# Twenty merged attention steps, codes masked into the weights, and work moved between engines, in an adaLN transformer block

## The diff under test

- The eight attention steps of a group become five: key pairs 1 and 7, 2 and 6, and 3 and 5 share a step (480 columns per head each), pair 0 (496) and pair 4 (240) stand alone. The matmuls stay the same; one exponential covers a whole step of a head. The cut is done per pair, as before.
- The rows of the next group's maxima go through a bank of the late maxima instead of the output bank of the attention, and are placed in a group's last step.
- The gate and up codes are masked by VectorE straight into the weight tile as 16-bit words; GpSimd's multiply is gone, and its factor of 2^14 goes into the scales once. Nine instead of six pieces are decoded before attention.
- Late modulation sums: GpSimd multiplies and ScalarE sums, instead of one VectorE operation for each of 16 tiles.
- The low half of the down weights (11 pieces) goes from VectorE to GpSimd.
- The maxima units lie in slightly other slots of the projection stage, and the loads of the packed pieces are interleaved with the last chunk's stores.

```diff
-    PAIRS_K = ST // 2
-    ORDER = [m for b in range(PAIRS_K // 2) for m in (b, PAIRS_K - 1 - b)]
-    STEPS = [(g, m) for g in range(NG) for m in ORDER]
+
+    BINS = [(0,), (4,), (1, 7), (2, 6), (3, 5)]
+    PLACES = len(BINS)
+    STEPS = [(g, ms) for g in range(NG) for ms in BINS]
+    PARTS_CUT = [sum(len(ms) for _, ms in STEPS[:u + 1]) for u in range(len(STEPS))]
     LAG = 2
     SLOTS = 3
-    ROWS_AT = LAG + 2
+    ROWS_AT = PLACES - 1
...
-    DECODED_EARLY = (0, 1, 1, 1, 1, 0, 1, 1)
-    DECODED = [(1, 0, 1, 0, 1, 0, 1, 0), (2, 0, 1, 0, 2, 0, 1, 1), (0, 1, 0, 1, 0, 1, 1, 1), (0, 1, 0, 1, 0, 1, 1, 1)]
+    DECODED_EARLY = (0, 1, 1, 1, 1, 2, 2, 1)
+    DECODED = [(1, 1, 1, 1, 1), (1, 1, 1, 1, 1), (1, 1, 1, 1, 1), (1, 1, 1, 0, 0)]
...
-    LATE_AT = {(2, 0): 0, (2, KT): 1, (3, 3): 2, (3, KT + 1): 3}
+    LATE_SUMMED_AT = {(2, 2): 0, (3, 0): 1, (3, 2): 2, (3, KT + 2): 3}
+    LATE_MODS_AT = {(2, KT): 0, (3, 2): 1, (3, KT): 2, (3, KT + 3): 3}
...
-            return y_ps[g % 2] if g else tp0
+            return mx0 if g else tp0
 
         def late_unit(u):
 
-            g, place = u // PAIRS_K, u % PAIRS_K
-            at = NBEFORE + (g + 2) * HG + place // 2
-            return MAX_ORDER[at:at + 1] if place % 2 == 0 else []
+            g, place = u // PLACES, u % PLACES
+            at = NBEFORE + (g + 2) * HG + place
+            return MAX_ORDER[at:at + 1] if place < HG else []
...
+        def seen_in(ms):
+            return sum(seen(m) for m in ms)
+
+        def part_of(ms, m, b):
+
+            first = seen_in(ms[:ms.index(m)]) + b * (R - 2 * m * RK)
+            return slice(first, first + R - (2 * m + b) * RK)
...
# GpSimd
-            def unpack(n):
-                pool.wait_ge(masked, n + 1)
-                k, p = n // GU_PIECES, n % GU_PIECES
-                nc.gpsimd.tensor_tensor(w_gu[:, k, p * PW:(p + 1) * PW], values_of(n, PW),
-                                        unit14[:, :].to_broadcast([P, PW]), ALU.mult).then_inc(decoded, 1)
...
+            def low_down(d):
+
+                pool.wait_ge(down_hi_done, d + 1)
+                nc.gpsimd.tensor_tensor(w_dn[:, d, 1, :], down_val[:, d % 2, :], w_dn[:, d, 0, :].bitcast(F32), ALU.subtract)\
+                  .then_inc(down_lo_done, 1)
...
+            def scale_late(n):
+                pool.wait_ge(late_loaded[n % 2], 16 * (n // 2 + 1))
+                for f in range(KT):
+                    nc.gpsimd.tensor_tensor(mod_late[n % 2][:, f, :], mod_late[n % 2][:, f, :], c_keep[:, :], ALU.mult)\
+                      .then_inc(late_scaled, 1)
...
+                    pool.wait_ge(silu_ready, 2)
+                    scale_late(0)
+                if e == 3:
+                    scale_late(1)
+                    scale_late(2)
+                if e == 4:
+                    scale_late(3)
+
             for u in range(len(STEPS)):
+                for n in PIECES_AT[u - 2] if u >= 2 else ():
+                    if n >= NGU:
+                        low_down(n - NGU)
...
# ScalarE
+            def sum_late(n, fs):
+
+                for f in fs:
+                    act.wait_ge(late_scaled, n * KT + f + 1)
+                    nc.scalar.activation(mod_late[n % 2][:, f, :], mod_late[n % 2][:, f, :], ACT.Copy,
+                                         accum_out=mods[:, MODS_LATE[n], f:f + 1]).then_inc(late_summed, 1)
...
-            for u, (g, m) in enumerate(STEPS):
-                place = u % PAIRS_K
+            for u, (g, ms) in enumerate(STEPS):
+                place = u % PLACES
                 for j in range(HG):
                     i = u * HG + j
                     act.wait_ge(sc_ready, i + 1)
                     if j == 0 and u >= SLOTS:
 
                         act.wait_ge(sums_done, u - SLOTS + 1)
-                    nc.scalar.activation(prob[:, u % SLOTS, j, 0:seen(m)], sc_ps[i % SB_BANKS][:, 0:seen(m)],
+                    nc.scalar.activation(prob[:, u % SLOTS, j, 0:seen_in(ms)], sc_ps[i % SB_BANKS][:, 0:seen_in(ms)],
                                          ACT.Exp, scale=HD ** -0.5).then_inc(prob_ready, 1)
                     if j == HG // 2 - 1:
 
-                        if place == ROWS_AT + 1 and g + 1 < NG:
+                        if place == ROWS_AT and g + 1 < NG:
...
# VectorE
-            def late_sum(n, f):
-                if f == 0:
-                    dve.wait_ge(late_loaded[n % 2], 16 * (n // 2 + 1))
-                modulation_sum(MODS_LATE[n], f, mod_late[n % 2], c_keep[:, :])
-
             def late_modulation(n):
+                dve.wait_ge(late_summed, (n + 1) * KT)
                 modulation(MODS_LATE[n])
-
-                dve.wait_ge(mods_ready, n + 3)
-                dve.sem_inc(late_used, 1)
...
-                nc.vector.tensor_scalar(words, words, 0x8E000000 - 2 ** 32, None, ALU.bitwise_and).then_inc(masked, 1)
+                if n < NGU:
+
+                    k, p = n // GU_PIECES, n % GU_PIECES
+                    if n in (0, NEARLY):
+                        dve.wait_ge(v_ready, ST if n else ST - TC)
+                    nc.vector.tensor_scalar(w_gu[:, k, p * PW:(p + 1) * PW].bitcast(I16),
+                                            words.bitcast(I16).rearrange("p (w h) -> p w h", h=2)[:, :, 1], 0x8E00 - 2 ** 16, None,
+                                            ALU.bitwise_and).then_inc(decoded, 1)
+                else:
+                    nc.vector.tensor_scalar(words, words, 0x8E000000 - 2 ** 32, None, ALU.bitwise_and).then_inc(masked, 1)
...
-                g, m = STEPS[u]
-                a = 2 * m * RK
+                g, ms = STEPS[u]
                 if u == 0:
                     dve.wait_ge(cap_placed, 1)
                 dve.wait_ge(prob_ready, HG * (u + 1))
-                blk = prob[:, u % SLOTS, :, 0:2 * (R - a)].rearrange("p j (b r) -> p j b r", b=2)[:, :, :, 0:RK]
                 cap = cap_ps[:, 0:RK].rearrange("p (j b r) -> p j b r", j=1, b=1).to_broadcast([P, HG, 2, RK])
-                nc.vector.tensor_tensor(blk, blk, cap, ALU.min).then_inc(prob_cut, 1)
-
-            for u, (g, m) in enumerate(STEPS):
-                place = u % PAIRS_K
-                if u:
-                    maxima(late_unit(u - 1))
-                else:
+                for m in ms:
+                    at0, w = part_of(ms, m, 0).start, R - 2 * m * RK
+                    blk = prob[:, u % SLOTS, :, at0:at0 + 2 * w].rearrange("p j (b r) -> p j b r", b=2)[:, :, :, 0:RK]
+                    nc.vector.tensor_tensor(blk, blk, cap, ALU.min).then_inc(prob_cut, 1)
...
# TensorE
-                if g > 1:
-                    pe.wait_ge(y_scaled, g - 1)
+                if g:
+                    pe.wait_ge(mx_free, unit[0])
...
-                    for b in range(2):
-                        kt = 2 * m + b
-                        last = nc.tensor.matmul(sc_ps[i % SB_BANKS][:, b * (R - a):b * (R - a) + R - a - b * RK],
-                                                k_st[0:STACK, h, kt * P:(kt + 1) * P], q_st[0:STACK, h, a + b * RK:R],
-                                                start=True, stop=True)
+                    for m in ms:
+                        for b in range(2):
+                            kt = 2 * m + b
+                            last = nc.tensor.matmul(sc_ps[i % SB_BANKS][:, part_of(ms, m, b)],
+                                                    k_st[0:STACK, h, kt * P:(kt + 1) * P], q_st[0:STACK, h, kt * RK:R],
+                                                    start=True, stop=True)
...
-                for b in range(2):
+                for m, b in [(m, b) for m in ms for b in range(2)]:
                     kt = 2 * m + b
-                    a = kt * RK
                     for j in range(HG):
                         h = g * HG + j
                         rows = slice(j * HD, (j + 1) * HD)
                         stat = v[:, kt, h * HD:(h + 1) * HD] if part == 0 else ones[:, 0:HD]
-                        last = nc.tensor.matmul(y_ps[g % 2][rows, part * R + a:(part + 1) * R], stat,
-                                                prob[:, u % SLOTS, j, b * (R - 2 * m * RK):seen(m) if b else R - a],
+                        last = nc.tensor.matmul(y_ps[g % 2][rows, part * R + kt * RK:(part + 1) * R], stat,
+                                                prob[:, u % SLOTS, j, part_of(ms, m, b)],
                                                 start=(place == 0 and b == 0 and part == 0),
-                                                stop=(place == PAIRS_K - 1 and b == 1 and part == 1),
+                                                stop=(place == PLACES - 1 and m == ms[-1] and b == 1 and part == 1),
```

More of the change, by code:

```diff
@@ L45 @@
 F32, F32R = mybir.dt.float32, mybir.dt.float32r
-F16, I32 = mybir.dt.float16, mybir.dt.int32
+F16, I32, I16 = mybir.dt.float16, mybir.dt.int32, mybir.dt.int16
 ALU = mybir.AluOpType
@@ L73, in adaln_rows @@
     UNITS_AT = {(2, 3): 4, (2, 4): 2, (2, 5): 2, (2, 6): 4, (2, 7): 4,
```

(72 more changed lines are left out.)

16 lines of the change are left out of this document (7 added, 9 removed).

## What the kernel has to compute

```python
mod = (silu(c) @ wmod).reshape(1, 6, 1, -1)          # c: 1x512, wmod: 512x3072
sa, ca, ga, sb, cb, gb = (mod[:, i] for i in range(6))
ga, gb = (sign(g) * max(abs(g), 0.25) for g in (ga, gb))
h = layernorm(x) * (1 + ca) + sa                     # x: 1x2048x512 fp32
x = x + ga * attention(h)                            # causal, 16 heads of 32, w_qkv, w_out, biases
h = layernorm(x) * (1 + cb) + sb
w_gu, w_down = fp4 tables * fp16 scales per group of 128   # 2816x512 and 512x1408, packed 8 to an int32
y = (silu(h @ w_gate.T) * (h @ w_up.T)) @ w_down.T
x = x + gb * y / rms(y)
```

## Baseline

| what | before |
|---|---|
| time, median of 3 (lowest to highest) | 283.04 us (281.89 to 284.72) |
| the profiled execution | 283.26 us, span 281.5 us on the slowest core |
| spans of the eight cores | 276.0 to 281.5 us |
| TensorE busy | 252.0 us (90%) |
| VectorE busy | 207.4 us (74%) |
| ScalarE busy | 163.4 us (58%) |
| GpSimd busy | 123.3 us (44%) |

### Profiler output for the unedited kernel

The page is one execution under the profiler, slowest core; times in us unless marked ns, Lnnn a source line. Parts: engine busy times, 40 slices in busy tenths (PEclk is TensorE's granted clock), DMA queues, the critical chain, the costliest instruction groups (busy, mean ns, idle before and its releaser), DMA issues.

```text
span 281.5 us, 6128 instructions; the slowest of 8 cores (276.0 to 281.5 us)
## 1 busy us (share of the span) xinstructions
PE 252.0 (90%) x2332; PEld 182.7 (65%) x2332; DVE 207.4 (74%) x436; ACT 163.4 (58%) x360; POOL 123.3 (44%) x122
## 2 busy tenths in 40 slices
PE   5699999995999989999999989879799895999991
PEld 3598789864666657666664557546565683678870
DVE  2769841656579989889869656999799877687754
ACT  5547697528511375243107576688888626787763
POOL 1052823861740019112203367587456403596760
PEclk9979999998899999999999798999999999799999
DMA  6999679587486663234671872434553100000001
GB/s 153 331 324 292 195 171 249 171 228 178 146 263 159 228 190 97 101 144 135 155 253 51 237 272 55 135 82 97 117 136 95 36 0 3 0 0 3 0 1 75
DMA packets 29295, 39.10 MB, mean 139 GB/s; under 512 B 2897, under 2 KB 18129, under 8 KB 29266
## 3 DMA queue, kind: packets, MB, share of 16 engines
q1 hardware_dynamic: 25136, 31.34, 38.3%
q10 hardware_dynamic: 4130, 7.37, 9.2%
HBM read 33.46 MB, written 5.24 MB: 138 GB/s over the span
## 4 chain that ended last, share of the span: by engine, by line
PE 46%; DVE 17%; ACT 11%; POOL 9%; DMA 8%; issue 7%; SPq 1%; POOLq 0%; ACTq 0%; DVEq 0%
PE bank L1277 16%; PE bank L1394 7%; DMA q_parts<-parts 5%; POOL gsum L578 5%; PE bank L1260 5%; PE banks_mx L1298 4%; ACT prob L774 4%; DVE banks_mx L965 2%; DMA xs<-in_x 2%; PE banks_tp L1218 2%; POOL w_lo_v L534 2%; DVE packed_sb L993 2%; PE banks_mx L1420 2%; DVE packed_sb L996 2%; DVE banks_tp L965 2%
## 5 line engine op out<-in xcount | busy, mean ns | idle before, releaser
L481 POOL TENSOR_TENSOR w_gu_sb<-packed_sb,unit 128x704 f16<-128x704 f16 x16 | 22.5, 1405 | 46.0 <-DVE packed_sb L996 46.0
L672 ACT COPY v<-bank 128x512 f32<-128x512 f32 x16 | 9.4, 588 | 34.3 <-PE bank L1277 34.3
L774 ACT ACTIVATE prob<-bank 128x496 f32<-128x496 f32 (+7 forms) x64 | 22.0, 401 | 11.9 <-PE bank L1370 11.7
L664 ACT ACTIVATE parts<-bank,bias_col 128x512 f16<-128x512 f32 (+1 forms) x20 | 12.9, 643 | 24.8 <-PE bank L1260 21.8
L520 POOL TENSOR_TENSOR ha_lo<-ht,ha_hi 128x512 fp32r<-128x512 f32 x10 | 12.8, 1287 | 31.8 <-ACT ha_hi L655 31.5
L951 DVE SCALAR_TENSOR_TENSOR parts<-bank,bias_col,parts 128x512 f16<-128x512 f32 (+1 forms) x20 | 13.8, 690 | 17.1 <-ACT parts L664 16.9
L1166 DVE SCALAR_TENSOR_TENSOR gu<-bank,sc,gu 128x256 f32<-128x256 f32 x44 | 19.8, 481 | 8.2 <-ACT gu L813 7.9
L970 DVE TENSOR_REDUCE max_part<-banks_mx 128x2 f32<-128x1024 f32 x14 | 17.1, 1223 | 10.4 <-PE banks_mx L1298 10.4
L1447 PE MATMUL bank<-h_hi,w_gu_sb 128*128 128x256 f16 x88 | 21.7, 287 | 2.8 <-POOL h_lo L569 1.3
L1394 PE MATMUL bank<-prob,v 128*32 128x256 f32 (+15 forms) x512 | 22.8, 296 | 1.0 <-DVE prob L1089 1.0
L813 ACT ACTIVATE gu<-bank,sc 128x256 f32<-128x256 f32 x44 | 19.2, 471 | 7.9 <-PE bank L1449 7.9
(11 more groups left out here) (180 smaller groups left out, 698.1 us busy)
## 6 DMA issues: line engine op xcount, KB each, us to landing
k_st<-k_parts SPq DMA_DIRECT2D x48, 128.0 KB, 3.2
packed_sb<-in_packed_gu SPq DMA_DIRECT2D x16, 352.0 KB, 4.5
k_parts<-parts SPq DMA_DIRECT2D x16, 256.0 KB, 4.1
mod_late<-in_wmod ACTq DMA_DIRECT2D x4, 1024.0 KB, 8.8
xs<-in_x ACTq DMA_DIRECT2D x3, 1024.0 KB, 10.8
packed_sb<-in_packed_dn SPq DMA_DIRECT2D x11, 256.0 KB, 3.2
w_stage<-in_w_qkv SPq DMA_DIRECT2D x2, 1024.0 KB, 13.9
mod_first<-in_wmod SPq DMA_DIRECT2D x3, 512.0 KB, 8.9
```

What stands on the lines that cost most here:

```text
L481: nc.gpsimd.tensor_tensor(w_gu[:, k, p * PW:(p + 1) * PW], values_of(n, PW), unit14[:, :].to_broadcast([P, PW]), ALU.mult).then_inc(decode ...
L774: nc.scalar.activation(prob[:, u % SLOTS, j, 0:seen(m)], sc_ps[i % SB_BANKS][:, 0:seen(m)], ACT.Exp, scale=HD ** -0.5).then_inc(prob_ready, 1)
```

## Forecast, written ahead of the run

Attention was taken as bound by TensorE waiting for ScalarE, with VectorE a second limit; projection by TensorE, VectorE close behind. 283.0 - 6.5 (attention) - 2.0 (projection) = 274.5 us, range 269 to 280.

## On the chip

The kernel now needs 1.1% less time.

The changed kernel takes 280.61 us (279.35 to 292.38, 14 runs) against 283.88 us for the kernel before (14 runs). The ratio is 0.9893, 95% interval 0.9861 to 0.9925: 1.1% faster, some 3 us. The forecast was 274.5 us with a range of 269 to 280. The highest times of both kernels are runs in which the cores of one die, sometimes of both, ran at a lower clock; the ratio leaves them out.

What follows compares the result with a forecast made beforehand.

Steps and rivals of the forecast that it cites:

- 2 us of stalls were to come back: Projection stage: taking the late sums from VectorE should return about 2 us of short stalls, with TensorE the limit.
- The adverse case: Projection: ScalarE stuck behind GpSimd's late products delays TensorE in two chunks, attention gains half: about 288 us; slower-by-over-1% chance 0.05.
- 6.5 us forecast: Attention stage: 6.5 of the 7.7 us that TensorE waits for exponentials would be won.
- The first step: Attention: TensorE loses its time to ScalarE, with waits for exponentials of 7.7 us; 48 of 128 exponentials are saved.
- only this idle time can go: Attention: score and value matmuls stay unchanged, so only TensorE's 7.7 us of waits for exponentials can shrink.
- 8.4 us at most, less because neighbours overlap: Attention: ScalarE's saving from 48 fewer exponentials at 0.176 us fixed cost each, as an upper bound.
- VectorE was to stop being a second limit: Attention: VectorE gives up 8.7 us of low halves and three decodes, so it no longer limits.
- eleven low halves of 793 ns: Attention: the low-half operations VectorE gives up, put at 8.7 us in all.
- about even: GpSimd's load: it drops one multiply and takes another, so little net change.
- The feed-forward stage was to keep its pace: Feed-forward stage, after attention: no change in time, with no term in the sum.

## Review

### Why the prediction was wrong

The direction was right and the size was not: 8.5 us were forecast, about 3 us came (280.6 us, ratio 0.989, outside the range of 269 to 280). The main cause of the measured outcome is one wait that the change put into the projection stage. On VectorE, the last late modulation stands ahead of two pairs of row maxima, and it needs the last late sum, which ScalarE does behind a copy that itself waits for TensorE. VectorE idles 5.4 us on every core, TensorE finds no free bank for 2.45 us, and on six of eight cores it then ran 3.4 to 6.8 us at the 1.2 GHz level, half its full clock. In the mean of the eight cores that is 2.45 us and half of 4.3 us, 4.6 us in all. Attention started at 154.4 us instead of 150.3. With that one modulation placed behind the maxima and nothing else changed, it started at 149.4 us and the kernel took 276.1 us, a ratio of 0.975 to the kernel before. With the late sums moved alone, in the kernel before, it got slower, 289.9 us, ratio 1.023.

Point by point:

- **Projection: 2 us of stalls were to come back, 4.1 us were lost.** This is the step that failed. "Taking the late sums from VectorE should return about 2 us of short stalls" counted VectorE's freed time and not the new hand-offs: from GpSimd to ScalarE to VectorE, each in order. Of the 2 us at most 0.8 were there: with the modulation in the better place, attention started at 149.4 us against 150.3 before, a difference within the spread of the cores. The adverse case that was named, at 288 us, had ScalarE stuck behind GpSimd's products in two chunks. What happened was one link further on and in one chunk: ScalarE waited only 0.36 us for a product there, and VectorE stood behind ScalarE.
- **Attention: 6.5 us forecast, 4.3 us measured (70.7 to 66.4 us), and only 1.8 us of it the way that was forecast.** The first step was right: the waits of TensorE for exponentials fell from 7.3 to 1.9 us, with 80 exponentials instead of 128. But "only this idle time can go" was to make 6.5 us, and TensorE's whole idle time fell by 1.8 us, from 9.5 to 7.7: it now waited 2.5 us for the next group's rows and 1.7 us more for the late maxima, and no longer for VectorE's cuts (1.0 us before). The other 2.5 us came off TensorE's busy time, which the forecast took as fixed; up to 1.1 of them because it was at the 1.2 GHz level for 3.8 us of the stage instead of 6.0, the rest without a reason shown. ScalarE's saving, "8.4 us at most, less because neighbours overlap", was 4.0 us of busy time (40.6 to 36.6 us in exponentials). The new waits are not causes by themselves: from the kernel with the better placed modulation, where attention took 67.0 us, placing the rows a step earlier through the output bank left it at 66.9 us and TensorE's idle time at 7.8, and the waits turned back into waits for exponentials.
- **VectorE was to stop being a second limit; it did not.** It went from 58.6 to 56.5 us busy in attention. The forecast had eleven low halves of 793 ns leave it there; nine of them stood in attention, the other two at the start of the feed-forward stage. Its eleven masks of down codes went from 427 to 1,202 ns beside GpSimd's new work. GpSimd's side was called "about even", which held for its own time (43.2 to 42.3 us in attention) and left out what it does to VectorE. With the low halves back on VectorE, and the modulation in the better place, the mask took 841 ns, VectorE was busy for 56.9 instead of 56.6 us although it did 9.5 us more of operations, and attention got 1.9 us shorter, 65.1 instead of 67.0 us. What made the mask go from 427 to 841 ns without the low halves on GpSimd is open. The Trainium skill (SBUF — State Buffer, Who interferes with whom) says that VectorE and GpSimd share a port pair that one instruction holds whole, and that VectorE's `tensor_scalar` can enter the modes that need it. The trace agrees: the masks, a `tensor_scalar`, went from 841 to 1,202 ns when the low halves ran on GpSimd; which mode they ran in, no trace shows.
- **The feed-forward stage was to keep its pace; it gained 2.0 us.** This term was put at nothing. The kernel before had its last two low halves on VectorE at the start of that stage, and GpSimd's last low part took 1.99 us beside them against 0.78 us; TensorE waited 1.34 us for it and then ran 3.4 us at the 1.2 GHz level on six of eight cores. With these two operations alone moved ahead of the output projection's sums, the tail fell from 57.2 to 55.1 us, as in the changed kernel (55.2).
- **The sum.** Forecast -6.5 and -2.0, nothing for the tail. The traces give -4.3, +4.1 and -2.0, which is -2.2 us in the mean span; the times of 14 runs each give about 3 us. Attention and projection nearly cancel, so that the kernel came out faster at all hangs on the 2.0 us of the tail, which the forecast put at nothing: the right direction was in part luck.

### What to carry to other kernels

When work leaves a full engine, look at the place where its result comes back: a wait in an in-order program should stand behind all work that is ready, and one position here cost more than 4 us, as much as attention gained from the merged steps and all that went with them. Price a move to GpSimd with what it does to VectorE's instructions beside it as well as with its own duration. And when a wait on a loaded engine is removed, see whether that engine's total is less; if not, the wait comes back under another name.

### What the runs showed of the hardware

- A VectorE mask of 128x512 words took 427 ns in the kernel before, 841 ns with only the scaling of down weights on GpSimd in the merged steps, and 1,202 ns with the low halves there too. Taking eleven low halves of 860 ns back to VectorE raised its busy time by 0.3 us. In the other direction a GpSimd subtraction of 128x256 went from 0.78 to 1.99 us beside two VectorE subtractions.
- After the same hole of 2.45 us, TensorE's granted clock fell to the 1.2 GHz level on six cores and stayed at 2.4 GHz on two; with only the late sums moved, the hole was 3.0 us and the clock fell on all eight. In the tail of the kernel before it fell on six cores after waits of 0.86 and 1.34 us close together. With the hole closed it was 1.00 on all eight from 112 to 132 us. Each fall in these places lasted 3.4 or 6.8 us.
- ScalarE's exponential of 480 columns takes 577 ns in the mean and one of 240 columns 413 ns in the attention stage; a late sum of 512 columns on ScalarE comes every 0.62 us, with its accumulator read included, which is no more than the 0.69 us of VectorE's product and sum in one, but GpSimd's 1.29 us for the product come on top.
